# Graph aggregation with experts: ring loads beside the strips, a turned last block, and one product for what the rounded diagonal leaves

**Profiler page.** How to read it: one execution, slowest core, us unless ns; L and a number is a source line. 1 busy time by engine, 2 the same in 40 slices (tenths; PEclk the granted TensorE clock), 3 DMA queues, 4 the chain that set the end, 5 groups by cost and what they waited for, 6 DMA issues and landing times.

```text
span 1263.9 us, 17629 instructions
## 1 busy us (share of the span) xinstructions
PE 1105.2 (87%) x5370; PEld 822.9 (65%) x5371; DVE 440.7 (35%) x1130; ACT 343.5 (27%) x644; POOL 160.8 (13%) x152
## 2 busy tenths in 40 slices
PE   4666666299999999999999999999999718999996
PEld 1333333275656566565777888888888707999995
DVE  6999999810101010100104131313131343333331
ACT  2888887501111111111100000100000003434342
POOL 1000000000000000000013020110202032434343
PEclk9999998699999999999999999999999958999998
DMA  8355444772324233422783344444432292444442
GB/s 222 137 206 209 200 200 198 278 249 83 125 83 156 84 134 117 142 89 72 254 303 127 113 146 151 134 139 151 146 121 67 70 329 53 71 71 69 67 71 28
DMA packets 83065, 179.07 MB, mean 142 GB/s; under 512 B 13282, under 2 KB 52139, under 8 KB 82885
## 3 DMA queue, kind: packets, MB, share of 16 engines
q1 hardware_dynamic: 70422, 159.73, 36.4%
q0 software_dynamic: 12144, 18.61, 7.2%
q10 hardware_dynamic: 447, 0.00, 0.0%
HBM read 114.37 MB, written 64.61 MB: 142 GB/s over the span
## 4 chain that ended last, share of the span: by engine, by line
PE 71%; DVE 9%; DMA 9%; issue 5%; SPq 3%; ACT 2%; DVEq 0%; POOL 0%; POOLq 0%; ACTq 0%
PE psum L699 35%; PE psum L728 7%; PE psum L718 7%; DMA out_dram<-yb,dest_i 7%; DVE pick_m L958 5%; PE psum L836 4%; PE psum L847 4%; PE psum L765 3%; PE psum L710 3%; PE psum L681 3%; DVE pick_s L958 2%; PE psum L702 2%; SPq L401 1%; DMA ring<-a_d 1%; DVE diag_f L1009 1%
## 5 line engine op out<-in xcount | busy, mean ns | idle before, releaser
L699 PE MATMUL psum<-ring,gp 128*128 128x512 f32 (+1 forms) x1400 | 324.0, 382 | 2.1 <-DVE diag_lo L1012 1.5
L699 PEld LDWEIGHTS psum<-ring,gp 128*128 128x128 f32 x1400 | 247.1, 188 | 49.1 <-issue 2.4
L699 PE MATMUL psum<-ring,xp 128*128 128x512 f32 (+1 forms) x700 | 174.8, 398 | 22.2 <-DVE diag_lo L1012 22.2
L681 PE MATMUL psum<-pick_m,pick_s 128*128 128x400 f16 x616 | 129.7, 357 | 69.2 <-DVE pick_m L958 28.4
L699 PEld LDWEIGHTS psum<-ring,xp 128*128 128x128 f32 x700 | 125.9, 190 | 56.0 <-issue 33.1
L681 PEld LDWEIGHTS psum<-pick_m,pick_s 128*128 128x128 f16 x616 | 62.9, 102 | 135.7 <-issue 112.2
L958 DVE TENSOR_TENSOR pick_m<-key,col_h 128x2800 f16<-128x2800 f16 x88 | 141.6, 1609 | 0.0
L836 PEld LDWEIGHTS psum<-xbT,w_now 128*128 128x128 f32 x864 | 106.9, 195 | 4.9 <-ACT xbT L618 2.2
L836 PE MATMUL psum<-xbT,w_now 128*128 128x128 f32 x864 | 107.6, 279 | 1.4 <-DVE w_now L1180 0.9
L489 POOL DMA_INDIRECT out_dram<-yb,dest_i x54 | 84.5, 1564 | 143.0 <-DMA out_dram<-yb,dest_i 103.5
L847 PE MATMUL psum<-we,hbT 128*128 x432 | 102.0, 379 | 0.0
(11 more groups left out here) (176 smaller groups left out, 843.1 us busy)
## 6 DMA issues: line engine op xcount, KB each, us to landing
ring<-a_d SPq DMA_DIRECT2D x60, 1280.0 KB, 5.7
a_d<-strip SPq DMA_DIRECT2D x60, 640.0 KB, 3.0
we<-in_L_ffn_W_dram SPq DMA_DIRECT2D x2, 4096.0 KB, 23.2
xb<-rows_d SPq DMA_DIRECT2D x54, 128.5 KB, 2.0
g_d<-g_st POOLq DMA_DIRECT2D x11, 512.0 KB, 2.9
ring<-a_d SPq DMA_DIRECT2D x10, 320.0 KB, 3.3
xp_f<-in_x_dram SPq DMA_DIRECT2D x1, 3072.0 KB
xs<-in_x_dram SPq DMA_DIRECT2D x1, 3072.0 KB
```

Of the source, the lines that this page charges most:

```text
L681: pe.matmul(psum[:, ds(off, MC)], pick_s[h][:, k, :], pick_m[h][:, k, :], start=False, stop=False, skip_group_check=True).then_inc(items_d ...
L699: mm = pe.matmul(to[:, 0:w], of, moving, start=(s == 0 and k == 0), stop=last and not mine)
```

**Timings so far.**

- time, median of 3 (lowest to highest): 1264.9 us (1263.83 to 1265.62)
- profiled execution: time, span: 1265.56 us, 1263.9 us
- TensorE products, busy share: 87% (5370)
- TensorE weight loads: 65%
- VectorE: 35% (1130)
- ScalarE: 27%
- GpSimd: 13%
- chain that ended last: PE 71%, DVE 9%, DMA 9%, issue 5%, SP queue 3%

**Reference program.**

```python
x = x + gnn(layernorm(x), edges)        # x: 3125 x 256, 53,125 edges
x = x + ffn(layernorm(x))

def gnn(h):                              # two layers
    h = (1 + eps1) * h + segment_sum(h[src], dst)      # 256 wide
    h = relu(relu(h @ W1a + b1a) @ W1b + b1b)
    h = (1 + eps2) * h + segment_sum(h[src], dst)      # 512 wide
    return relu(h @ W2a + b2a) @ W2b + b2b

def ffn(x):                              # 8 experts, the best two of each row, without weights
    mask = one_hot(top_k(x @ Wg + bg, 2)).sum(-2)
    y = gelu(x @ W1[e] + b1[e]) @ W2[e] + b2[e]        # for every expert e
    return sum over e of mask[:, e] * y[e]
```

**Change tried.**

- The first ring buffer lies below the strips' memory, the others where a strip buffer is free earlier; the first two ring loads are issued after the fourth strip, the third after the last strip but one. GpSimd makes the first block's four diagonals.
- The row statistics are taken during the build, and the normalisation starts among the last strip copies.
- `own_term`: the rest of the rounded diagonal, a column `lo_c`, is multiplied with both parts of the tile's own features into one matrix (`own0`, `own1`, `own2`); one product per group of 128 features against a rounded identity adds it (`own_rest`), in place of one for each part against `diag_lo`.
- The seventh block of the second layer has the counts as weights and 512 features as columns (`last_sums`); its sum is biased, turned (`turn_z`) and put through relu.
- The order at the end of the second layer changes, the expert weights are loaded among the last sums, four of eight fills are issued by ScalarE, and `block_cmp` is made by two wide operations.

```diff
...
+        SLOT = 2 * SG * SW * 4
+        SLOTS = (X2 - 18432 - 2 * SLOT, X2 - 18432, X2 - 18432 - SLOT)
...
+            for e in experts:
+                end = engine.value_load(ends_i[0:1, e:e + 1], min_val=e * RB * P, max_val=e * RB * P + N)
+                engine.dma_start(rows_d[ds(end, P), :], fill[:, :]).then_inc(fill_put, 16)
...
             for s in range(STRIPS):
                 w = SW if s < STRIPS - 1 else SLAST
-                for q in range(QG):
+                for q in range(parts_of(s)):
                     sp.wait_ge(evac, min((s + 1) * (SW // DT) + 2 * q, ATILES) // 2)
-                    ts = slice(q * SG, q * SG + SG)
+                    ts = slice(q * SG, q * SG + SG) if parts_of(s) > 1 else slice(0, TILES)
                     sp.dma_start(a_d[s, :, ts, 0:w], strip[:, s % 2, ts, 0:w].bitcast(F32)).then_inc(strip_put[s], 16)
-            for s in range(STRIPS - 2, STRIPS):
-                sp.wait_ge(strip_put[s], 16 * QG)
+                if s == 3:
+                    load_group(0, 0, 0)
+                    load_group(0, 0, 1)
+                if s == STRIPS - 2:
+                    sp.wait_ge(strip_put[s], 16 * parts_of(s))
+                    load_group(0, 0, 2)
...
-            sp.wait_ge(ring_used, 2 * BLKS * QG)
-            for b in range(BLKS - 2, BLKS):
-                put_residual(b)
+
+            put_residual(BLKS - 2)
+            sp.wait_ge(ring_used, group_of(1, BLKS - 1, 2))
             sp.dma_start(we1[:, :, :, :].rearrange("p e k n -> p (e k) n"),
                          W1.rearrange("e (k p) n -> p (e k) n", p=P)).then_inc(expert1_in, 16)
+            sp.wait_ge(ring_used, group_of(1, BLKS - 1, 4))
             sp.dma_start(we2[:, :, :, :].rearrange("p e k n -> p (e k) n"),
                          W2.rearrange("e (k p) n -> p (e k) n", p=P)).then_inc(expert2_in, 16)
             sp.dma_start(b2_all[:, :, :].rearrange("p e d -> p (e d)"),
                          b2.rearrange("e d -> (e d)").rearrange("(a n) -> a n", a=1).to_broadcast([P, E * D])).then_inc(bias2_in, 16)
+            put_residual(BLKS - 1)
...
-            for e in range(E):
-                end = sp.value_load(ends_i[0:1, e:e + 1], min_val=e * RB * P, max_val=e * RB * P + N)
-                sp.dma_start(rows_d[ds(end, P), :], fill[:, :]).then_inc(fill_put, 16)
+            fill_ends(sp, range(0, E // 2))
...
+            pool.wait_ge(ring_in[0], 16)
+            for j in range(BW):
+                here = ring_first[:, j // 2, j, (j % 2) * P:(j % 2) * P + P]
+                pool.tensor_scalar(diag_p[:, j, :], ident[:, :], scale[:, 0:1], None, ALU.mult).then_inc(diag_sum, 1)
+                pool.wait_ge(diag_sum, 3 * j + 1)
+                pool.tensor_tensor(diag_p[:, j, :], diag_p[:, j, :], here.bitcast(F32), ALU.add).then_inc(diag_sum, 1)
+                pool.wait_ge(diag_sum, 3 * j + 2)
+                pool.tensor_copy(here, diag_p[:, j, :]).then_inc(diag_sum, 1)
+                pool.wait_ge(diag_sum, 3 * j + 3)
+                pool.tensor_tensor(diag_p[:, j, :], diag_p[:, j, :], here.bitcast(F32), ALU.subtract).then_inc(first_diag, 1)
...
+                elif p + NB // 2 == ATILES // 2:
+                    act.wait_ge(var_made, 1)
+                    act.activation(ln[:, 1, :], ln[:, 0, :], ACT.Sqrt).then_inc(root_made, 1)
+                elif p + NB // 2 == ATILES // 2 + 1:
+                    act.wait_ge(rstd_made, 1)
+                    for t in range(SG):
+                        norm(t)
+            for t in range(SG, TILES):
+                norm(t)
...
+            def last_residual():
+                act.wait_ge(z_turned, 1)
+                act.activation(a2T[:, :, 0:P], bank[((BLKS - 1) % 2) * 4 + 1].rearrange("p (f n) -> p f n", f=KH),
+                               ACT.Relu).then_inc(a2T_out, KH)
+
+            for b in range(BLKS - 1):
                 residual(b)
                 root(b)
                 take_turned(b)
+            last_residual()
+            root(BLKS - 1)
+            take_turned(BLKS - 1)
+            fill_ends(act, range(E // 2, E))
...
+                at_end = (L, b) == (0, 0)
+                if at_end:
+                    pe.wait_ge(first_diag, BW)
+                elif diag_of(b, q):
+                    pe.wait_ge(own_made, own_upto[L, b, q])
+
+                def own_rest(j, last):
+                    for f in range(F):
+                        mm = pe.matmul(bank[base + f][:, j * P:j * P + P], own_of(L, b)[:, j, f * P:f * P + P], ident_r[:, :],
+                                       start=False, stop=last)
+                    return mm
+
                 for s in range(q * SG, q * SG + SG):
-                    mine = s in tiles_of(b)
+                    mine = s in tiles_of(b) and not at_end
                     for k in range(2):
                         for f in range(F):
-                            last = s == TILES - 1 and k == 1
+                            last = s == TILES - 1 and k == 1 and not mine and not at_end
                             to, of = bank[base + f], pieces[:, s, k, f * P:f * P + P]
-                            moving = (ring[:, g % 3, :, s % SG, :] if w == BW * P else ring[:, g % 3, 0, s % SG, 0:P])
-                            mm = pe.matmul(to[:, 0:w], of, moving, start=(s == 0 and k == 0), stop=last and not mine)
-                            if mine:
-                                j = s - b * BW
-                                mm = pe.matmul(to[:, j * P:j * P + P], of, diag_lo[:, (L * BLKS + b) % 2, j, :], start=False, stop=last)
+                            moving = (ring_of(g)[:, :, s % SG, :] if w == BW * P else ring_of(g)[:, 0, s % SG, 0:P])
+                            mm = pe.matmul(to[:, 0:w], of, moving, start=(s == 0 and k == 0), stop=last)
+                    if mine:
+                        mm = own_rest(s - b * BW, s == TILES - 1)
+                if at_end and q == QG - 1:
+                    pe.wait_ge(own_made, BW)
+                    for j in range(BW):
+                        mm = own_rest(j, j == BW - 1)
                 mm.then_inc(ring_used, 1)
...
+            def last_sums(q):
+
+                b = BLKS - 1
+                g, to = group_of(1, b, q), bank[(b % 2) * 4]
+                pe.wait_ge(ring_in[g % 3], 16 * (g // 3 + 1))
+                if diag_of(b, q):
+                    pe.wait_ge(own_made, own_upto[1, b, q])
+                for s in range(q * SG, q * SG + SG):
+                    mine = s in tiles_of(b)
+                    for k in range(2):
+                        mm = pe.matmul(to, ring_of(g)[:, 0, s % SG, 0:P], gp[:, s, k, :], start=(s == 0 and k == 0),
+                                       stop=s == TILES - 1 and k == 1 and not mine)
+                    if mine:
+                        mm = pe.matmul(to, ident_r[:, :], own2[:, 0, :], start=False, stop=s == TILES - 1)
+                mm.then_inc(ring_used, 1)
+
+            def turn_z():
+                pe.wait_ge(z_made, 1)
+                for f in range(KH):
+                    mm = pe.transpose(bank[((BLKS - 1) % 2) * 4 + 1][:, f * P:f * P + P], a2T[:, KH - 1, f * P:f * P + P], ident[:, :])
+                mm.then_inc(z_turned, 1)
+
 
             for b in range(BLKS - 2):
                 if b >= 1:
...
                 sums(1, b + 1, 4)
             b = BLKS - 2
             pe.wait_ge(slots_made, b)
-            sums(1, b + 1, 0)
+            last_sums(0)
             out_product(b)
-            for q in range(1, QG):
-                sums(1, b + 1, q)
+            for q in range(1, QG - 1):
+                last_sums(q)
             turn_rows(b)
+            last_sums(QG - 1)
+            gate(b)
+            turn_z()
+            place(b)
             out_product(b + 1)
-            gate(b)
             turn_rows(b + 1)
-            place(b)
             gate(b + 1)
...
+
             with v.Fori(1, IGROUPS // TB) as n:
+                v.bn_stats(stats[:, ds(n + (XEARLY - 1), 1), :].rearrange("p t k -> p (t k)"),
+                           xp_f[:, ds(n + (XEARLY - 1), 1), 1, :].rearrange("p t d -> p (t d)"))
                 for h in range(TB):
                     v.wait_ge(items_done, n * (TB * IG) + (h - TB + 1) * IG)
                     onehot_group(n * (TB * IG) + h * IG, h)
...
-            v.wait_ge(x_in, 32)
-            for t in range(TILES):
-                ins = v.bn_stats(stats[:, t, :], xp_f[:, t, 1, :])
-            then(ins)
+            for t in range(XEARLY + IGROUPS // TB - 1, TILES):
+                v.bn_stats(stats[:, t, :], xp_f[:, t, 1, :])
+            then(v.memset(real[:, :], 0.0))
             rstd_of(0, TILES, root_made, 1, var_made)
...
+            def own_term(L, b, j, t):
+
+                pieces, to = (xp, gp)[L], own_of(L, b)[:, j, :]
+                small = own_lo[L][:, :]
+                then(v.tensor_scalar(small, pieces[:, t, 1, :].bitcast(F32), lo_c[:, t:t + 1], None, ALU.mult))
```

(41 more changed lines are left out.)

**Forecast.** TensorE was taken to bound the two aggregations and VectorE's one-hot tables the build, with two junctions outside both; 1265 - 18 + 6 - 16.6 - 10 - 15 = 1211 us, range 1199 to 1228 us.

**After the run.** Run time went down by 3.0%.

The kernel takes 1226.98 us (four runs, 1225.61 to 1227.63) against 1264.77 us before; the ratio is 0.9700 (0.9683 to 0.9717), 37.8 us less. The profiled execution's span is 1225.5 us against 1263.9. 1211 us was forecast, 1199 to 1228 as the range: the direction holds, the time lies at the upper end, and of a sum of 54 us 38 came.

A forecast was written before the change was run, and what follows sets the result against it.

The forecast's parts named there:

- First junction: Start of the first sums: ring and four diagonals ready earlier, sums wait only for normalised features at about 227 us; 18 us less.
- 6 us back for statistics in the build: Build: 21 of 25 statistics move into a loop where VectorE is nearly always busy, costing about 6 us.
- The rest of the diagonal: Aggregation sums: small 128-column products for the diagonal's rest fall from 300 to about 154, 16.6 us less.
- VectorE's longer chain hidden in its waits for the ring: Diagonals on VectorE: the longer chain per diagonal should hide in long ring waits; no time charged.
- The last block turned: Layer two's last block: 200 small products become 50 wide, 1.5 us given back for a diagonal wait; 10 us less.
- Tail: Sums' end to first expert block: early loads, split fills, merged compares; about 31 us instead of 46.5, 15 us less.
- The other side: Six dependent VectorE steps add 1.5 us per diagonal, 75 us before the sums; about 1286 us; slower given 0.02.

**Why the forecast had the direction right and the sum too large.**

The main cause first. The kernel went from 1264.8 to 1227.0 us for two reasons above all. The first sums start at 231.7 us, not at 245.3, because the ring's first buffers lie beside the strips and are filled, and their diagonals made, during the build: with both put back behind the strips the sums started at 252.2 us and the kernel took 20.6 us more. And the tail between the last sum and the first expert rows is 34.5 us, not 46.3, because the expert loads go out among the last sums: put back behind them, they held the queue for 30 us, the tail was 52 us and the kernel took 16.4 us more. The turned last block is worth 8.1 us (undone alone), the own terms 2.5 to 6.2 us (undone alone, by the spans and by the ratios). These do not add up to 37.8, since each of the two large undoings leaves its place worse than it was before the change: the sums start 6.9 us later than then, the tail is 6 us longer.

- **First junction: 18 us less, 6 us back for statistics in the build.** The net is right (13.6 us for 12), and that the sums would wait for the normalised features holds: the parts of the first five tiles are written at 229.7 us, and the sums start at 231.7. But neither term came as forecast, and that the two errors nearly cancel is luck. The statistics cost little: VectorE's tables end at 219.4 us, 0.7 later than before. And from the last table to the first sums it is 12.2 us in place of 26.6, so the other term is 14.4, not 18: the features were expected at about 227 us even without the statistics. The last strip copies do end 5.7 us later, about the 6 us expected, but above all because ScalarE normalises five tiles in front of them.
- **The rest of the diagonal: 16.6 us less, VectorE's longer chain hidden in its waits for the ring.** The first half held, the second is the step that failed. A tile's own rest costs TensorE less, as forecast in kind: layer one's sums are 5.7 us shorter, and four full blocks of layer two in a row take 228.6 us, not 235.3. But 6.4 us were lost between the layers, where TensorE waits 6.9 us in place of 0.5. VectorE had time enough on the whole; what counts is whose work stands behind the diagonals in its order. There four of them (10.4 us, 3.9 before) stood in front of what the rounding of the sixth block's features left, which VectorE has to take before these features are stored to HBM; the stores stood in front of ScalarE's copy, and TensorE waited for the copy. With that work and the diagonals taken in turn the wait was 1.8 us and the span 5.9 us shorter, with the own terms kept; with the own terms undone it was 0.5 us. The trace of before showed the place: ScalarE was through with the stored tiles at 612.9 us, 0.4 us before TensorE ended the product that its next copy needs, so there was almost nothing to hide in. VectorE runs what it is given in order, and so the work that was ready at 579.7 us ran at 591.5; the Trainium skill, "TensorE: Matmul & The Clock Gate", in "Architectural detail: the array is 16× 32×32, not 1× 128×128", says that VectorE's queue is strictly first in, first out, and this trace agrees.
- **What the wait cost beyond itself** was not in the sum at all. The stretch after it became 3.5 us longer, where the smaller products should have made it about 2 shorter (five tiles at 2.30 us, 2.72 before). The windows below show the granted clock near its lower level after the wait: two tiles took 6.8 us, the next two 4.6. The second block of layer two then waits 3.5 us for an own term (1.5 us before the change, for a diagonal), after which the clock is low again, and 40 wide products take 10.9 us, 9.3 at the full clock. Taking VectorE's work in turn did not mend this: there the clock fell after the wait of 1.8 us too (0.64 in the next 4.7 us), the second wait was 3.6 us, and the stretch as long within 0.6 us. With the own terms undone it was 3.3 us shorter.
- **The last block turned: 10 us less.** Right in size. Its first group and the rest give some 9 us by the stretches (2.1 of the 3.6 us before the sixth block's product, as 40 small products of 0.114 us and 10 wide ones of 0.24 make it, and 7.1 after), and 8.1 us by undoing it. The wait on its last diagonal, given as 1.5 us, was 1.1.
- **Tail: 15 us less, from 46.5 to about 31.** 11.8, to 34.5. The trace says where it came from: the fills, ready to go, no longer stand behind the loads (7.7 us), four in place of eight stand on one queue (4.3 us), and gating and placing are done 2.5 us sooner. Against it the last fill lands 7.8 us after its issue, 5.2 before, and that is most of what is missing. The two wide compares gained nothing that shows here: what they lead to was done at 997.2 us, and the fills landed at 1004.4. With 1 MB of loads left away the fills landed in 5.7 us at most, but then the scattered rows ended the tail, 1.7 us earlier, and the time was the same within its interval; so the loads seem to slow the fills, and there was little more to gain.
- **The other side, VectorE's chain eating all gains at 75 us,** was the right mechanism at the wrong scale: it shows in two places, as waits longer by 6.4 us and 2 us, not at each of 50 diagonals.

In sum: the start came out 1.6 us better, the last block 1 us and the tail 3 us worse, and the own terms, with what they lost at and after the junction, about 12 us worse than forecast. So the step that failed, VectorE's longer chain taken as hidden, makes most of the 16 us between forecast and result.

Windows of the change around the two waits (us; busy us and count of TensorE's products, its weight loads, VectorE, ScalarE and GpSimd; then granted clock of TensorE, DMA share, GB/s):

```profile
585.00:594.00 9.00, 8.96 (x38) 5.24 (x36) 7.26 (x17) 0.00 (x0) 1.06 (x2) 1.00 0.47 167
594.00:600.80 6.80, 0.00 (x0) 0.00 (x0) 0.98 (x2) 1.50 (x4) 0.53 (x1) 0.60 0.98 333
600.80:606.00 5.20, 5.13 (x15) 4.27 (x16) 0.40 (x1) 0.01 (x1) 0.53 (x1) 0.54 0.48 188
606.00:612.00 6.00, 6.00 (x33) 5.03 (x31) 0.00 (x0) 0.00 (x0) 0.00 (x0) 1.00 0.87 321
...
663.70:668.00 4.30, 4.30 (x12) 3.45 (x13) 3.92 (x11) 0.00 (x0) 0.00 (x0) 0.61 0.35 142
```

TensorE idles from 594.0 to 600.9, and the granted clock, 1.00 until then, is 0.54 in the 5.2 us from 600.8 on, near its lower level of 1.2 GHz. The first eight wide products take 3.78 us; eight of them at the full clock take about 1.9. After the second wait, which ends at 663.7, it is 0.61 over 4.3 us.

**What to carry to other kernels.**

A helper engine with 60% idle time can still be the one that sets a date: before its work on one path is lengthened, read what stands behind that work in its own order at the layer's junctions, where stores, copies and the next stage meet. If there is almost no slack there, what is added in front of it is paid nearly in full (6.5 us more work, 6.4 us more wait here), and taking the two kinds of work in turn may give much of it back without touching either. And in a tail look for the queue that holds the last small transfers behind large loads: here the place of the loads gave most, and a shorter chain of instructions could show only after it.

**What the runs showed of the hardware that was not expected.**

One VectorE instruction that takes 0.35 us elsewhere took 8.06 us after the change, and 7.98 before it. The timeline of the change:

```profile
647.10 14.09 POOL L521 TENSOR_TENSOR xs<-xs,b2b_all 128x6400 f32<-128x6400 f32 x1 [13.76 <-DMA xs<-in_x_dram]
...
653.28 8.06 DVE L1136 SCALAR_TENSOR_TENSOR diag_f<-ident,scale,ring 128x128 f32<-128x128 f32 x1 [18.96 <-DMA ring<-a_d]
...
663.70 10.91 PE L783 MATMUL psum<-ring,gp 128*128 128x512 f32 x40 [3.49 <-DVE own L1122]
```

It starts 6 us into GpSimd's long addition and ends at 661.3, 0.15 us after that (661.2); TensorE's second wait hangs on it. The Trainium skill, "SBUF — State Buffer", in "SBUF: two separate sides", says that VectorE, in an operation with two inputs in SBUF, and GpSimd, in one that reads SBUF, take a shared port for a whole instruction and shut the other out. This trace agrees.

In the build, beside VectorE's tables, GpSimd's casts of 128x128 elements took 0.29 to 1.56 us each, and its products with a scalar 2.41 to 3.44 us.
